# Attention's q and k turned by VectorE's block transpose, and its reciprocals spread in one f32r pass

**Profiler page.** The page is one execution under the profiler, slowest core; times in us unless marked ns, Lnnn a source line. Parts: engine busy times, 40 slices in busy tenths (PEclk is TensorE's granted clock), DMA queues, the critical chain, the costliest instruction groups (busy, mean ns, idle before and its releaser), DMA issues. The chain is left out here.

```text
span 2722.4 us, 50377 instructions
## 1 busy us (share of the span) xinstructions
PE 2221.4 (82%) x15500; PEld 1545.4 (57%) x15500; DVE 1470.1 (54%) x2269; ACT 1192.6 (44%) x1396; POOL 1148.1 (42%) x712
## 2 busy tenths in 40 slices
PE   4079994999879999999998508999587953999978
PEld 1079993777634555455544307998364531666646
DVE  4933334776634444443453593333584568666667
ACT  2022223666567666766673102222123433666622
POOL 2034443777757656765663103444001112444400
PEclk9589996999989999999998858999798975999989
DMA  4859944666632222222220456994301100000001
GB/s 154 328 165 300 300 110 129 200 201 188 190 124 82 71 77 69 89 67 76 69 89 8 150 217 192 303 299 85 106 31 56 58 31 23 24 31 31 24 28 46
DMA packets 246786, 328.35 MB, mean 121 GB/s; under 512 B 12577, under 2 KB 213665, under 8 KB 234017
## 3 DMA queue, kind: packets, MB, share of 16 engines
q1 hardware_dynamic: 228256, 301.93, 33.8%
q0 software_dynamic: 18432, 25.18, 4.9%
HBM read 230.60 MB, written 100.66 MB: 122 GB/s over the span
## 5 line engine op out<-in xcount | busy, mean ns | idle before, releaser
L1129 POOL TENSOR_TENSOR attn_total<-attn_total,attn_pr 128x1024 f32<-128x1024 f32 x128 | 303.9, 2374 | 206.1 <-ACT attn_pr L1151 198.0
L1146 ACT ACTIVATE attn_pr<-attn_pS 128x1024 f32<-128x1024 f32 x256 | 248.1, 1021 | 224.9 <-PE attn_pS L1184 224.9
L1151 ACT ACTIVATE attn_pr<-attn_pr 128x2048 f32<-128x2048 f32 x128 | 244.8, 1912 | 9.8
L1196 PE MATMUL attn_pO<-attn_pr,attn_qkv 128*64 128x512 f32 x1024 | 248.0, 605 | 1.3 <-ACT attn_pr L1151 1.3
L869 POOL TENSOR_TENSOR heads_rn<-heads_ss,const_minus_half 128x16 f32<-128x16 f32 x64 | 207.0, 3248 | 78.0 <-DVE heads_ss L825 77.3
L631 PE MATMUL moe_b_pH<-moe_b_xgT,moe_b_w 128*128 128x128 f32 x1536 | 185.7, 280 | 0.0
L631 PE MATMUL moe_a_pH<-moe_a_xgT,moe_a_w 128*128 128x128 f32 x1536 | 185.1, 280 | 0.0
L631 PEld LDWEIGHTS moe_b_pH<-moe_b_xgT,moe_b_w 128*128 128x128 f32 x1536 | 176.9, 194 | 7.9 <-issue 7.9
L631 PEld LDWEIGHTS moe_a_pH<-moe_a_xgT,moe_a_w 128*128 128x128 f32 x1536 | 176.3, 193 | 7.9 <-issue 7.9
L1125 POOL TENSOR_TENSOR attn_total<-attn_pr 128x1024 f32<-128x1024 f32 x64 | 152.3, 2380 | 60.9 <-ACT attn_pr L1151 56.4
L938 PE MATMUL heads_pc<-heads_w,heads_xT 128*128 128x512 f32 x384 | 153.3, 399 | 8.7 <-DVE heads_xT_lo L818 8.7
(11 more groups left out here) (411 smaller groups left out, 4823.0 us busy)
## 6 DMA issues: line engine op xcount, KB each, us to landing
moe_a_w<-in_w SPq DMA_DIRECT2D x48, 1024.0 KB, 6.1
qkv<-heads_qkv SPq DMA_DIRECT2D x96, 512.0 KB, 3.3
attn_qkv<-qkv SPq DMA_DIRECT2D x64, 768.0 KB, 4.4
moe_b_w<-in_w SPq DMA_DIRECT2D x48, 1024.0 KB, 6.1
moe_a_w<-in_w SPq DMA_DIRECT2D x48, 256.0 KB, 8.8
moe_b_w<-in_w SPq DMA_DIRECT2D x48, 256.0 KB, 8.8
all_x<-x SPq DMA_DIRECT2D x16, 512.0 KB, 5.9
gz<-mamba_proj_gz SPq DMA_DIRECT2D x32, 256.0 KB, 2.0
```

The lines of the kernel that those rows point to most:

```text
L1129: pool.tensor_tensor(total[:, p], total[:, p], pr[:, b, :, j, :], ALU.add).then_inc(added, 1)
L1146: act.activation(pr[:, p % 2, :, j, :], pS[:, j % 2], ACT.Tanh).then_inc(tanh_ready, 1)
L1151: act.activation(keys, keys, ACT.Exp, scale=CLAMP * DH ** -0.5).then_inc(exp_ready, 1)
L1196: last = pe.matmul(pO[rows, :], qkv[:, p % 4, j, 2, rows], pr[:, p % 2, v, j, :], start=(j == 0), stop=(j == GT - 1))
```

**Timings so far.**

- median of 3 runs: 2724.8 us (2724.73 to 2725.94)
- the profiled execution's own time: 2724.11 us
- its span in the trace: 2722.4 us
- busy over the span: PE, DVE, ACT, POOL: 2221.4, 1470.1, 1192.6, 1148.1 us
- q1, the hardware DMA queue: 228256 packets, 301.93 MB, 33.8% of 16 engines
- HBM read, written: 230.60 MB, 100.66 MB

**Computes.**

```python
q, k, v = (split(q), split(k), split(v))          # b, heads, 512, 64
q = _head_rmsnorm(q, q_gamma)
k = _head_rmsnorm(k, k_gamma)
sim = jnp.einsum('bhid,bhjd->bhij', q, k)
sim = jnp.tanh(sim / SOFTCLAMP) * SOFTCLAMP
sim = sim * DIM_HEAD ** (-0.5)
attn = jax.nn.softmax(sim, axis=-1)
out = jnp.einsum('bhij,bhjd->bhid', attn, v)
out = out.transpose(0, 2, 1, 3).reshape(b, n, HEADS * DIM_HEAD)
return out @ Wo
```

**Patch.**

`project_heads` stores q, k and v as three planes of a pair in DRAM instead of side by side for each token. `attend` loads q and k of a pair in four DMAs, one for each group of 32 dims, as blocks of 32 x 32, so that VectorE's block transpose makes dims x tokens of them in SBUF (`flat`); TensorE's transposes and their PSUM banks are gone, and the splits read `flat`. v has loads and semaphores of its own. `px` has two banks, used in turn. The reciprocals are rounded to f32r, the remainder goes to the neighbouring row, and `spread` (now f32r, with both rows set) adds the two in one f32r product. The load of `wo` is issued last, with its own semaphore.

```diff
 project_heads, sync:
-sp.dma_start(qkv_dram[bass.ds(n, 1), :, t * P:(t + 1) * P, a, :].rearrange("n q p d -> p (n q) d"),
+sp.dma_start(qkv_dram[bass.ds(n, 1), :, a, t * P:(t + 1) * P, :].rearrange("n q p d -> p (n q) d"),
              qkv[:, t, a].rearrange("p (q h) d -> p q (h d)", q=PAIRS)).then_inc(stored[t], 16)
 attend, sync:
-def load(n, p):
-    sp.dma_start(qkv[:, p % 4].rearrange("p t a d -> p t (a d)"),
-                 qkv_dram[bass.ds(n, 1), p].rearrange("n (t p) a d -> p (n t) (a d)", p=P)
-                 ).then_inc(qkv_landed[p % 4], 16)
+def load_qk(n, p):
+    for c in range(4):
+        rows = slice(32 * c, 32 * c + 32)
+        sp.dma_start(qk[rows, p % 4].rearrange("i a (b j) -> i (a b) j", j=32),
+                     qkv_dram[bass.ds(n, 1), p, 0:2, :, rows].rearrange("n a (b i) j -> i (n a b) j", i=32)
+                     ).then_inc(qk_landed[p % 4], 16)
+def load_v(n, p):
+    sp.dma_start(vs[:, p % 4], qkv_dram[bass.ds(n, 1), p, 2].rearrange("n (t p) d -> p (n t) d", p=P)
+                 ).then_inc(v_landed[p % 4], 16)
...
+coming = (n, p + 4) if p < 4 else (n + 1, p - 4)
+wait_at(sp, k_turned, m + 1, ready)
+load_qk(*coming)
 wait_at(sp, pv_ready, m + 3, ready)
-load(*((n, p + 4) if p < 4 else (n + 1, p - 4)))
+load_v(*coming)
...
-for p in range(4):
-    load(0, p)
+load_qk(0, 0)
 sp.dma_start(gamma[:], gamma_dram).then_inc(landed, 16)
-sp.dma_start(wo[:], wo_dram).then_inc(landed, 16)
+load_v(0, 0)
+for p in range(1, 4):
+    load_qk(0, p)
+    load_v(0, p)
+sp.dma_start(wo[:], wo_dram).then_inc(wo_landed, 16)
 attend, vector, turn_pair:
+wait_at(dve, qk_landed[p % 4], 128 * n + (64 * (p // 4) + 64), ready)
...
+dve.transpose(flat[:, 0, :], qk[:, p % 4, 0, :]).then_inc(q_turned, 1)
+dve.transpose(flat[:, 1, :], qk[:, p % 4, 1, :]).then_inc(k_turned, 1)
...
-dve.tensor_copy(kT[:, v, :], turned[:, 1, :]).then_inc(hi_ready, 1)
+dve.tensor_copy(kT[:, v, :], flat[:, 1, :]).then_inc(hi_ready, 1)
...
 attend, vector, use, "sums":
-dve.reciprocal(rec[:], px[:]).then_inc(rec_ready, 1)
+dve.reciprocal(rec[:], px[:, bank, :]).then_inc(rec_made, 1)
...
+dve.tensor_copy(rec_hi[:], rec[:]).then_inc(rec_rounded, 1)
...
+dve.scalar_tensor_tensor(out=rec_both[:], in0=rec_hi[:].bitcast(F32), scalar=second[:, 0:1], in1=rec[:],
+                         op0=ALU.mult, op1=ALU.add).then_inc(rec_ready, 1)
 attend, tensor:
-def turn_pair(n, p):
...
-            last = pe.transpose(turned[:, a, t * P:(t + 1) * P], qkv[:, p % 4, t, a, :], const.ident[:])
...
-last = pe.matmul(px[:], spread[:, which % 4].rearrange("p v d -> p (v d)"), rec[:], start=True, stop=True)
+last = pe.matmul(px[:, bank, :], spread[:, which % 4].rearrange("p v d -> p (v d)"), rec_both[:], start=True, stop=True)
...
-turn_pair(0, 0)
-pe.wait_ge(landed, 32)
+pe.wait_ge(wo_landed, 16)
```

More of the change, by code:

```diff
@@ L962, in attend @@
         scale = s.sb("scale", [P, PAIRS])
-        qkv = s.sb("qkv", [P, 4, GT, 3, P])
+        qk = s.sb("qk", [P, 4, 2, SEQ])
+        vs = s.sb("vs", [P, 4, GT, P])
+        flat = s.sb("flat", [P, 2, SEQ])
         qT, qT_lo = s.sb("qT", [P, 2, SEQ], F32R), s.sb("qT_lo", [P, 2, SEQ], F32R)
@@ L970, in attend @@
         rec = s.sb("rec", [P, SEQ])
+        rec_hi, rec_both = s.sb("rec_hi", [P, SEQ], F32R), s.sb("rec_both", [P, SEQ], F32R)
         column = s.sb("column", [P, 2, 32])
-        spread = s.sb("spread", [P, 4, 2, DH])
-        turned = s.ps("turned", [P, 2, SEQ])
+        second = s.sb("second", [P, 1])
+        spread = s.sb("spread", [P, 4, 2, DH], F32R)
         pS = s.ps("pS", [P, 2, 2, SEQ])
         pO = s.ps("pO", [P, SEQ])
-        px = s.ps("px", [P, SEQ])
-        landed = s.sem("landed")
-        qkv_landed = s.sems("qkv_landed", 4)
+        px = s.ps("px", [P, 2, SEQ])
+        landed, wo_landed = s.sem("landed"), s.sem("wo_landed")
+        qk_landed, v_landed = s.sems("qk_landed", 4), s.sems("v_landed", 4)
         columns_set, spread_set, setup = s.sem("columns_set"), s.sem("spread_set"), s.sem("setup")
@@ L983, in attend @@
         pv_ready, raw_kept, added = s.sem("pv_ready"), s.sem("raw_kept"), s.sem("added")
-        px_psum, px_free, rec_ready = s.sem("px_psum"), s.sem("px_free"), s.sem("rec_ready")
+        px_psum, px_free = s.sem("px_psum"), s.sem("px_free")
+        rec_made, rec_rounded, rec_ready = s.sem("rec_made"), s.sem("rec_rounded"), s.sem("rec_ready")
         stored = s.sem("stored")
@@ L1000, in use_at @@
                     if isinstance(n, int) and n == 0:
-                        return (what, n, which, k - len(later)) if k >= len(later) else None
-                    return what, (n if k >= len(later) else n - 1), which, USES * n + (k - len(later))
+                        return (what, n, which, k - len(later), (k - len(later)) % 2) if k >= len(later) else None
+                    return what, (n if k >= len(later) else n - 1), which, USES * n + (k - len(later)), (k - len(later)) % 2
             return None
@@ L1006, in epilogue @@
             for k, (place, what, which) in enumerate(later):
-                step(what, BATCH - 1, which, USES * BATCH + (k - len(later)))
+                step(what, BATCH - 1, which, USES * BATCH + (k - len(later)), (k - len(later)) % 2)
         def over_batches(eng, batch):
@@ L1034, in batch @@
                         if not (isinstance(n, int) and n == BATCH - 1 and p >= PAIRS - 4):
+                            coming = (n, p + 4) if p < 4 else (n + 1, p - 4)
+                            wait_at(sp, k_turned, m + 1, ready)
+                            load_qk(*coming)
                             wait_at(sp, pv_ready, m + 3, ready)
-                            load(*((n, p + 4) if p < 4 else (n + 1, p - 4)))
+                            load_v(*coming)
                         if p == 5 and not (isinstance(n, int) and n == 0):
-                            wait_at(sp, px_free, USES * n + 1, ready)
+                            wait_at(sp, px_free, USES * n + 2, ready)
                             store(n - 1)
-                for p in range(4):
-                    load(0, p)
+                load_qk(0, 0)
                 sp.dma_start(gamma[:], gamma_dram).then_inc(landed, 16)
-                sp.dma_start(wo[:], wo_dram).then_inc(landed, 16)
+                load_v(0, 0)
[3 more added lines that the diff above has]
+                sp.dma_start(wo[:], wo_dram).then_inc(wo_landed, 16)
                 over_batches(sp, batch)
-                sp.wait_ge(px_free, USES * BATCH + 1)
+                sp.wait_ge(px_free, USES * BATCH + 2)
                 store(BATCH - 1)
@@ L1053, in turn_pair @@
                     v, m = p % 2, PAIRS * n + p
+                    wait_at(dve, qk_landed[p % 4], 128 * n + (64 * (p // 4) + 64), ready)
+                    if not (isinstance(n, int) and m == 0):
+                        wait_at(dve, q_free, m, ready)
+                        wait_at(dve, k_free, m, ready)
+                    dve.transpose(flat[:, 0, :], qk[:, p % 4, 0, :]).then_inc(q_turned, 1)
+                    dve.transpose(flat[:, 1, :], qk[:, p % 4, 1, :]).then_inc(k_turned, 1)
                     wait_at(dve, q_turned, m + 1, ready)
-                    dve.tensor_scalar(qT[:, v, :], turned[:, 0, :], scale[:, p:p + 1], None, ALU.mult).then_inc(hi_ready, 1)
+                    dve.tensor_scalar(qT[:, v, :], flat[:, 0, :], scale[:, p:p + 1], None, ALU.mult).then_inc(hi_ready, 1)
                     wait_at(dve, k_turned, m + 1, ready)
-                    dve.tensor_copy(kT[:, v, :], turned[:, 1, :]).then_inc(hi_ready, 1)
+                    dve.tensor_copy(kT[:, v, :], flat[:, 1, :]).then_inc(hi_ready, 1)
                     wait_at(dve, hi_ready, 2 * m + 1, ready)
-                    dve.scalar_tensor_tensor(out=qT_lo[:, v, :], in0=turned[:, 0, :], scalar=scale[:, p:p + 1],
+                    dve.scalar_tensor_tensor(out=qT_lo[:, v, :], in0=flat[:, 0, :], scalar=scale[:, p:p + 1],
                                              in1=qT[:, v, :].bitcast(F32), op0=ALU.mult, op1=ALU.subtract
@@ L1062, in turn_pair @@
                     wait_at(dve, hi_ready, 2 * m + 2, ready)
-                    dve.tensor_tensor(kT_lo[:, v, :], turned[:, 1, :], kT[:, v, :].bitcast(F32), ALU.subtract
+                    dve.tensor_tensor(kT_lo[:, v, :], flat[:, 1, :], kT[:, v, :].bitcast(F32), ALU.subtract
                                       ).then_inc(k_free, 1)
@@ L1069, in keep_raw, with use @@
                     if p % 4 == 0 and not (isinstance(n, int) and n == 0):
-                        wait_at(dve, px_free, USES * n - 8 if p < 4 else USES * n - 3, ready)
+                        wait_at(dve, px_free, USES * n - 7 if p < 4 else USES * n - 2, ready)
                     dve.tensor_copy(raw[:, p, :], pO[:]).then_inc(raw_kept, 1)
-                def use(what, n, which, number):
+                def use(what, n, which, number, bank):
                     wait_at(dve, px_psum, number + 1, ready)
                     if what == "sums":
```

(51 more changed lines are left out.)

**Effect.** The edit cost 2.4% of the run time.

| | before | after |
|---|---|---|
| median | 2724.77 us (2724.3 to 2725.94) | 2790.65 us (2789.07 to 2792.3) |
| ratio | | 1.0241, 95% interval 1.0223 to 1.0259: slower |
| span of the profiled execution | 2722.4 us | 2787.3 us |
| first to last start of a score matmul | 768.9 to 1465.8 us | 775.1 to 1536.3 us |
| q1 packets, share of 16 engines | 228256, 33.8% | 494496, 37.1% |

A forecast was written before the change was run, and what follows sets the result against it. TensorE, 99% busy, sets the pace; 115 us taken off it shrink to 53 through VectorE's series and reciprocal delays, less a 15 us later start: net about 38, so 2687 us, range 2640 to 2775, faster 0.62.

The forecast's parts named there:

- the gain in the batches: Attention's steady part: after VectorE's series and the delays behind reciprocals, about 6.6 us saved a batch, 53 us in eight batches.
- the later start: Start of attention: wo lands behind four pair loads and TensorE waits for it, so the start comes some 15 us later.
- GpSimd, slowed by VectorE's SBUF traffic, would only trim the gain: Attention: VectorE's extra SBUF traffic slows GpSimd, which would only trim the gain; no size or chance of its own.
- The SBUF operands may give some of the time back: VectorE in each pair: SBUF operands may give back some of the 1.4 us of two added operations; no size given.
- A series of 8.7 us in a slot: Slots with two spreads: the chain from scores through splits to the next scores takes 8.7 us, against TensorE's 7.4 alone.
- Two operations of about 1.1 us together behind each reciprocal: Behind each reciprocal (3.36 us): two new operations of about 1.1 us delay TensorE again, twice a batch.
- The turns (a pair's eight transposes) and the second pass of the spreads: TensorE in attention: turns 1.05 us a pair, spread from 1.12 us to about a third; together about 1.8 us a pair.
- Two transposes at 0.68 us: VectorE in each pair: two more 128x512 operations at the cast's 681 ns cost 1.4 us.
- Loads of about 8 us a pair, or 12 if small runs cost as much as large ones: Loads: 8 us a pair, hidden; rival: about 12, DMA sets the pace, about 2790 us (slower in all: 0.32).

**Why the prediction was wrong.**

The main cause: VectorE's new operations work from SBUF, and those of them that take two operands there, or run faster there than from PSUM, wait until the GpSimd addition then running has ended. All told they lay held for 93.6 us. With GpSimd's additions cut to a thirty-second the changed kernel took 2715.4 us; the same cut made the kernel before 35 us longer, all in a later layer's routing, and less these 35 us the changed kernel takes 2680 us instead of 2790.65: about 110 us hang on the additions' length, more than the 66 us lost. The forecast was 2687 us, faster by 38, with a range up to 2775. Without holds its sum would about have stood: a batch of eight pairs would have saved 5.8 us (84.6 instead of 90.4), where 6.6 was forecast. That it would have come so near is partly luck: the gain in the batches was forecast too large, and the later start too costly.

Point by point:

- *GpSimd, slowed by VectorE's SBUF traffic, would only trim the gain.* This is the step that failed, and it had the wrong engine waiting. The hold works both ways, but not for the same price: the 42 additions that began under one of VectorE's SBUF operations took 2.64 us instead of 2.37, all of them together 2.43 instead of 2.38 in the kernel before; VectorE's first split, that of q, took 1.22 us in the mean against 0.44 alone. The engine that came second waited for what the first had begun, an addition is longer than a split, and VectorE was the one on TensorE's path.
- *The SBUF operands may give some of the time back.* They do when alone (0.44 us for the split that took 0.74 from PSUM). With the transposed q and k written to PSUM, and the bank for the sums and spreads single again to make room, the split takes 0.71 every time and the kernel 2726.6 us: with the slower form, by 0.27 us each, it is 64 us faster in all.
- *A series of 8.7 us in a slot (one pair's turn) with two spreads, where TensorE alone would need 7.4.* Right as long as nothing is held: with short additions these slots take 8.6 to 9.0 us in the steady part. In the change they take 9.0 to 15.3. The sum has a slip here: 14.4 us a batch, less 1.3 in each of four such slots and 1.1 behind each of two reciprocals, leaves 7.0 us and not 6.6, 3 us in all.
- *Two operations of about 1.1 us together behind each reciprocal*, the rounding and the adding of the remainder. Alone they take 1.18 us; in the change they took 1.43 and 1.54 in the mean. TensorE stood up to 4.8 us there, and the clock granted to it was 0.66 in the mean in the 5 us in which one such wait ended (the lower of its two levels, 1.2 GHz, for a part of them), against 1.00 in the 5 us before. With the reciprocals in PSUM, one declaration changed, the kernel took 2741.0 us, 50 less; with the f32 reciprocals and spread back, 2711.3; and the f32r reciprocals and spread put alone into the kernel before made it 2776.0. This half of the change loses by itself.
- *The turns (a pair's eight transposes) and the second pass of the spreads taken off TensorE.* Right in kind, too large in size: the slots with the output projection, which have no spread, fell from 15.24 to 14.37 us and from 14.93 to 14.06, so a pair's turns were worth 0.87 us where 1.05 was forecast; a spread fell from 1.12 to 0.53 us, a half and not the third forecast.
- *Two transposes at 0.68 us.* Right: 0.71 and 0.67. By themselves they cost little: with the f32 reciprocals and spread back, the rest of the change is 13 us faster than before, although its splits are still held 48 times of 64.
- *Loads of about 8 us a pair, or 12 if small runs cost as much as large ones, which would give 2790 us.* The measured time lies on that figure by chance. The DMA share of 0.36 over a pair's 12.2 us is 4.4 us, v and the stores of the output included, and no wait of VectorE for q and k shows in the steady part.
- *A start 15 us later, as the output weights land last.* From the projection's last matmul to the first score it is 32.8 us instead of 28.5: 4 us.

The Trainium skill's page "SBUF — State Buffer", section "Who interferes with whom", says that VectorE and GpSimd share one pair of ports, that whoever issues first has it for the whole instruction and the other "fully blocks", and that this touches VectorE's two-port modes and its operations with two SBUF inputs while GpSimd reads SBUF, as the additions do. The trace agrees: held operations end 0.28 us behind the addition (0.55 for `rec_both` and `kT_lo`, with two SBUF inputs), and 59 transposes, with one SBUF input, passed under additions untouched. It belonged among the rivals, with a price of up to one addition, 2.4 us, each time.

How the 50 us behind the reciprocals divide between the wait itself and the lower clock was not separated. The holds' two places also shift each other, as the slots move against the additions, so their savings (50 and 64 us) need not add up.

**What to carry to other kernels.**

Before moving a VectorE operand from PSUM to SBUF, look at what GpSimd runs at that moment: here the price was up to one whole GpSimd instruction, 2.4 us each time, and the remedy one operand left in PSUM, slower alone and faster in company. Where TensorE has other work meanwhile, such a hold is partly hidden (with the f32 reciprocals and spread back, 45.9 us of holds went with 28.1 us of waits); behind a step that TensorE waits for, it cost its length, and part of TensorE's clock behind the wait (0.66 granted instead of 1.00). Where a group's mean lies far above its minimum, look for the instruction under which the long ones start before trusting the mean.

**What the runs showed of the hardware that was not expected.**

- A VectorE copy or tensor_scalar of 128x512 f32 to f32r, SBUF to SBUF, takes 0.41 to 0.44 us alone, and from PSUM 0.68 to 0.74.
- Runs of 128 B were cheaper than feared: a pair's four loads of 1,024 runs each and one of 512 runs of 512 B, with the output's stores, keep the 16 DMA engines busy about 4.4 us.
- VectorE's block transpose writes PSUM at nearly the speed of SBUF: 0.72 and 0.68 us for 128x512 f32, against 0.71 and 0.67.
